# Softmax denominators: tile pairs added by DMA, fewer sums on TensorE

## The diff under test

The sums of tiles 9, 11 and 12 leave TensorE; tiles 14 and 15 stay there. Four pairs of slots, (2, 3), (5, 6), (8, 9) and (11, 12), are merged by a DMA that GpSimd issues and that adds the second slot to the first in SBUF, 1 MB each, after the values product has read the first. GpSimd then adds the first slot of each pair, out of order, so it makes nine additions a task in place of ten. ScalarE waits for the merge before it writes the second slot again.

```diff
-    BY_PE = [9, 11, 12, 14, 15]
-    BY_POOL = [k for k in range(KT) if k not in BY_PE]
+    BY_PE = [14, 15]
+    MERGED = [(2, 3), (5, 6), (8, 9), (11, 12)]
+    BY_POOL = [0, 1, 4, 2, 7, 5, 10, 8, 13, 11]
+    MERGE_AFTER = {1: 0, 3: 1, 4: 2, 6: 3}
...
                         old = (kt - RING) % KT
+                        of = g if kt >= RING else g - 1
+                        for p, (first, second) in enumerate(MERGED):
+                            if j == 0 and old == second and of >= 0:
+                                act.wait_ge(sem(f"merged{p}"), 16 * (of + 1))
                         if j == 0 and old in BY_POOL:
...
                 def turn(g):
                     acc = prob_sum[:, g % 2, :]
+
+                    def made(kt):
+
+                        s = (seq_last if g == TASKS - 1 else seq).index(("scores", kt, QB - 1))
+                        pool.wait_ge(sem("unit_emptied"), QB + NU * g + s + 1)
+
                     for n in range(1, len(BY_POOL)):
                         kt = BY_POOL[n]
-                        s = (seq_last if g == TASKS - 1 else seq).index(("scores", kt, QB - 1))
-                        pool.wait_ge(sem("unit_emptied"), QB + NU * g + s + 1)
+                        made(kt)
+                        for p, (first, second) in enumerate(MERGED):
+                            if kt == first:
+                                pool.wait_ge(sem(f"merged{p}"), 16 * (g + 1))
                         other = probs[:, BY_POOL[0] % RING, :] if n == 1 else acc
                         pool.tensor_tensor(acc, other, probs[:, kt % RING, :], ALU.add)\
                             .then_inc(sem("pool_added"), 1)
                         if n == OUT_AFTER and g:
                             normalise(g - 1)
+                        if n in MERGE_AFTER:
+                            p = MERGE_AFTER[n]
+                            first, second = MERGED[p]
+                            made(second)
+                            pool.wait_ge(sem("pv_done"), KT * g + first + 1)
+                            pool.dma_start(probs[:, first % RING, :], probs[:, second % RING, :],
+                                           accum_op=ALU.add).then_inc(sem(f"merged{p}"), 16)
                         pool.wait_ge(sem("pool_added"), NADD * g + n)
```

## The computation

```python
q = q.reshape(b, t, h, dh).transpose(0, 2, 1, 3)
k = k.reshape(b, t, h, dh).transpose(0, 2, 1, 3)
v = v.reshape(b, t, h, dh).transpose(0, 2, 1, 3)
attn = jnp.einsum('bhqd,bhkd->bhqk', q, k) * scale
attn = jax.nn.softmax(attn, axis=-1)
attn_out = jnp.einsum('bhqk,bhkd->bhqd', attn, v)
```

## Baseline

| | before |
|---|---|
| median of three runs, us | 1815.0 (1814.57 to 1817.21) |
| profiled execution, us | 1817.48 |
| its span, us | 1815.7 |
| TensorE busy, us (share of the span) | 1663.6 (92%) |
| VectorE busy | 1245.1 (69%) |
| ScalarE busy | 905.9 (50%) |
| GpSimd busy | 992.8 (55%) |
| TensorE busy from 1215 to 1710 us | 491.93 of 495.00 |
| GpSimd busy from 1215 to 1710 us | 425.39 of 495.00 |
| one addition on GpSimd, mean ns | 4583 |
| ones-matmuls of `sums`, instructions and mean ns | 600, 592 |

### One profiled run, no edit

One profiled execution on the slowest core, in us unless ns is written; L12 is line 12 of the kernel. 1 busy time (PEld: TensorE's weight loads), 2 busy tenths in 40 slices (PEclk: granted clock), 3 DMA queues, 4 the chain that ended last, 5 costly groups with the idle time before them and its releaser, 6 DMA issues. The chain is left out here.

```text
span 1815.7 us, 31193 instructions
## 1 busy us (share of the span) xinstructions
PE 1663.6 (92%) x11848; PEld 1077.6 (59%) x11848; DVE 1245.1 (69%) x3015; ACT 905.9 (50%) x1778; POOL 992.8 (55%) x495
## 2 busy tenths in 40 slices
PE   2799999999999999984499999999999999999966
PEld 2588878887788888763254445445445444554325
DVE  3467777677777776654697778777787777787204
ACT  2345454454444554432036666666666666666630
POOL 6743333333333300000038998888988888988860
PEclk9799999999999998996569999999999999999978
DMA  4313333333223221213541035221242323221039
GB/s 80 36 21 82 74 75 74 86 71 71 70 53 73 63 71 60 70 59 105 123 93 35 14 71 117 47 65 42 58 95 47 69 63 65 62 47 30 1 119 359
DMA packets 150468, 132.35 MB, mean 73 GB/s; under 512 B 88252, under 2 KB 116976, under 8 KB 147056
## 3 DMA queue, kind: packets, MB, share of 16 engines
q1 hardware_dynamic: 131696, 110.78, 23.6%
q0 software_dynamic: 9216, 11.16, 5.2%
q10 hardware_dynamic: 9408, 8.43, 1.3%
HBM read 73.69 MB, written 56.36 MB: 72 GB/s over the span
## 5 line engine op out<-in xcount | busy, mean ns | idle before, releaser
L1408 DVE TENSOR_REDUCE part_max<-ab 128x1 f32<-128x512 f32 x960 | 594.6, 683 | 171.5 <-PE ab L1230 169.8
L1362 ACT ACTIVATE probs<-ab 128x512 f32<-128x512 f32 x960 | 498.1, 602 | 290.2 <-PE ab L1297 288.2
L1390 POOL TENSOR_TENSOR prob_sum<-prob_sum,probs 128x2048 f32<-128x2048 f32 x135 | 618.7, 4583 | 9.5
L121 POOL DMA_INDIRECT emb<-in_emb,idx_blk x256 | 245.5, 959 | 358.4 <-PE tb L430 251.4
L1230 PE MATMUL ab<-ks,qs 96*128 96x512 f32 x960 | 401.5, 431 | 35.3 <-DMA ks<-scr_hi 33.2
L1297 PE MATMUL ab<-qs,ks 98*128 98x512 f32 x960 | 403.0, 426 | 4.8 <-ACT probs L1362 4.7
L1297 PEld LDWEIGHTS ab<-qs,ks 98*128 98x128 f32 x960 | 181.0, 190 | 244.2 <-ACT probs L1362 106.1
L1261 PE MATMUL ab<-probs,vs 128*32 128x512 f32 x1920 | 255.7, 604 | 0.0
L1230 PEld LDWEIGHTS ab<-ks,qs 96*128 96x128 f32 x960 | 190.3, 199 | 88.5 <-issue 34.7
L1390 POOL TENSOR_TENSOR prob_sum<-probs 128x2048 f32<-128x2048 f32 x15 | 68.7, 4581 | 177.3 <-ACT probs L1362 177.3
L371 POOL TENSOR_SCALAR resid<-h,res_scale,shift 128x256 f32<-128x256 f32 x64 | 39.5, 628 | 198.9 <-DVE shift L859 198.4
(11 more groups left out here) (182 smaller groups left out, 2775.9 us busy)
## 6 DMA issues: line engine op xcount, KB each, us to landing
ks<-scr_hi SPq DMA_DIRECT2D x68, 256.0 KB, 4.7
scr_hi<-hi SPq DMA_DIRECT2D x52, 256.0 KB, 3.4
scr_lo<-lo SPq DMA_DIRECT2D x52, 256.0 KB, 3.7
ks<-scr_lo SPq DMA_DIRECT2D x34, 256.0 KB, 4.1
vs<-scr_v SPq DMA_DIRECT2D x136, 64.0 KB, 4.1
scr_resid<-resid SPq DMA_DIRECT2D x16, 512.0 KB, 2.6
scr_v<-v SPq DMA_DIRECT2D x32, 256.0 KB, 3.1
res<-scr_resid SPq DMA_DIRECT2D x16, 512.0 KB, 7.4
```

Of the source, the lines that this page charges most:

```text
L121: pool.indirect_dma_start(emb[:, par, tile, ECOL[i]:ECOL[i + 1]], None, tables[i], bass.IndirectOffsetOnAxis(ap=idx_blk[:, par, i, tile:ti ...
L1362: act.activation(probs[:, kt % RING, j * 512:j * 512 + 512], score_bank[i % 3][:, :], ACT.Exp, scale=SCALE).then_inc(sem("unit_emptied"), 1)
L1390: pool.tensor_tensor(acc, other, probs[:, kt % RING, :], ALU.add)\
L1408: dve.tensor_reduce(part_max[:, r % 2, qt, j:j + 1], max_bank[i % 3][:, :], AX.X, ALU.max)\
```

## A guess before measuring

TensorE was taken to set the pace: three sums of about 0.85 us fewer per task give 36 us over fourteen tasks, less about 3 us lost in the fifteenth, from 1815.0 us to 1782 us, range 1776 to 1845 us.

## On the chip

Faster: a run takes 1.6% less time than it did.

The changed kernel took 1787.36 us (median of four runs, 1785.85 to 1789.99) beside 1816.11 us for the kernel before (median of four, 1814.57 to 1817.54): ratio 0.9843, 95% interval 0.9826 to 0.9860. It is faster by 28.75 us. One more run of the kernel before stands behind 1816.11 us than behind the 1815.0 us from which the forecast started.

The account below looks back on a forecast made before the run.

Parts of the forecast that it names:

- The price of a sum: TensorE steps of four heads' key tile: 3.93 us with ones-matmuls, 3.07 us without, so about 0.85 us a sum.
- The fourteen full tasks: Three sums fewer on TensorE per task save 2.55 us of a 54.70 us period, 36 us in fourteen tasks.
- GpSimd off the path: GpSimd is idle for 7.03 us of each period; its additions and normalisation take the other 47.67 us.
- One addition against four issues: On GpSimd, four issues at 1.0 to 1.3 us cancel one addition of about 4.65 us; work stays 47 to 48 us.
- The order of the additions: GpSimd's merged tile 8 addition must end before the next task's tile 0 exponentials; some 2 us slack if landing within 7 us.
- The landing of 1 MB: Each merge's transfer inside SBUF was estimated to land in 7 to 10 us, just inside the slack.
- the danger that the forecast named: Merges take 13 us or more, GpSimd and ScalarE wait, tasks lengthen some 4 us: 1840 us; chance of slower 0.32.
- The last task: Fifteenth task, shorter steps, ended by GpSimd: nothing back and a loss of about 3 us from added waits.

## Review

### Why the prediction was right

Main cause. The kernel is faster because TensorE, which is busy almost without a gap in the fourteen full tasks (435.00 of 435.00 us before, 433.74 after, from 1215 to 1650 us; the fifteenth and last task has no maxima of a following task beside it), makes three sums fewer in each, and GpSimd and the DMA queues take them over without becoming the slowest. Putting three sums back into the changed kernel, and nothing else, took it from 1787.36 us to 1821.74 us, and lengthened the fourteen full tasks by 36.14 us. Taking the merges out, and nothing else, left those tasks as they were (732.38 us beside 731.12 us).

- The price of a sum. The forecast read 0.85 us from two neighbouring steps, one with a sum and one without. The three sums put back cost 0.83 us each over the first thirteen tasks. The records of those matmuls would have misled: the eight of a sum are 592 ns each, and their group, which covers 1.04 us, starts before the group ahead of it has ended. Only the distance between steps tells what they add.
- The fourteen full tasks. Forecast 36 us less; the profile shows 34.41 us less (765.53 to 731.12 us), which is 0.82 us a sum: the price was read a little high, and why single steps show more than the whole stays open. The merges are not the reason. With the three sums put back the first thirteen tasks took 710.34 us beside 710.18 us before; only in the fourteenth did TensorE, after a wait of 1.39 us for a load, run at a granted clock of 0.50 for a while, which the kernel before, with the same wait, did not.
- GpSimd off the path. The forecast took this from GpSimd's 7.03 us of idle time per task. The kernel before with one addition less kept 54.66 us a task beside 54.68 us, which shows it.
- One addition against four issues. The forecast had 1.0 to 1.3 us an issue, to cancel one addition, and 47 to 48 us of work in a task. An issue held GpSimd 0.59 us and the addition behind it read 0.3 us longer, so about 0.9 us; GpSimd's busy time, 17.1 us less with 15 additions of 4.58 us fewer, leaves 0.86 us for each of the 60 issues. Between two first additions 52.21 us apart GpSimd worked 46.2 us. So the issues were sized too high, in the direction that helped.
- The order of the additions. The forecast named the deadline, the addition of merged tile 8 ahead of the exponentials of the next task's tile 0, and counted 2 us of slack, a little over 3 with what ScalarE can spare. The margin was about 4 us in one task and 1.0 us in the tightest, so it held, and narrowly.
- The landing of 1 MB. The forecast said 7 to 10 us; the median was 7.6 us, single ones 6.9 to 11.3 us. GpSimd waited 14.5 us in all for merges before its additions. The profile also puts 4.6 us of ScalarE's idle time down to GpSimd, but in four spells of 1.05 to 1.35 us, where about 1.0 us before a tile is usual, so no wait for a slot is shown. One more transfer of 1 MB ahead of each merge raised the median to 10.1 us, each full task by 3.85 us and the time to 1848.56 us, so the danger that the forecast named was real and close: it gave 4 us a task and 1840 us for merges of 13 us or more. Such a one did come (12.9 us, behind which TensorE stood for 5.36 us), but the median was 10.1 us; the run also added an issue of 0.6 us per merge, and doesn't part the two. In the last task one merge took 16.8 us, and that task 8.63 us more. The Trainium skill, page "DMA: Bandwidth & Descriptors", section "Anatomy of one DMA — SWDGE (gpsimd) path", fits a transfer issued by GpSimd as about 2.0 us plus its bytes over 436 GB/s, which for 1 MB makes an estimate of 4.4 us. The plain copy of 1 MB to DRAM in the run with the second transfer agrees (4.6 us); the accumulating one inside SBUF took 7.6 us when alone in its queue, so here the measurement decides; why it took longer stays open.
- The last task. The forecast expected nothing back and a loss of 3 us; it lost 2.90 us (52.45 to 55.35 us). GpSimd ends it: TensorE waited 10.19 us for its last addition. With the merges left out the last task took 51.61 us, so they cost it 3.7 us. They don't cost more because without them GpSimd stood idle for 4.21 us before its second addition, until ScalarE had made tile 4; with them it issues a merge in that time.
- What is left of the difference. The forecast was 33 us less, the profiled spans differ by 31.6 us, and the medians by 28.75 us. The profile shows 1.38 us more behind the stage and 1.47 us less ahead of it; the remaining 2.9 us lie between the profiled executions (1817.48 and 1785.85 us) and the medians: the profiled execution of the changed kernel is the fastest of its four. The cause of this scatter stays open.

### What to carry to other kernels

Price work taken off the bottleneck engine by the distance between like steps with and without it, not by its records. Before moving work to an engine with idle time, lay its new order against the deadlines of the buffers, and give the longest landing, not the median, its place there. Stages with another bottleneck (here the last task) pay for the helper and get nothing.

### What the runs showed of the hardware

- Accumulating 1 MB from SBUF into SBUF landed in 7.6 us, a plain copy of 1 MB from SBUF to DRAM in 4.6 us. Between 1215 and 1650 us the mean share of the DMA engines was 0.68 in the changed kernel and 0.28 without the merges, and TensorE was busy 433.74 and 433.25 of the 435.00 us: the traffic took nothing from it.
- A stall can cost more than its length. After 5.36 us of waiting in the kernel with the second transfer, a group of eight values matmuls took 1.94 us in place of 1.07 us. In the changed kernel, after 10.19 us of waiting, the final sum also took 1.94 us; the windows of the changed kernel ahead of the wait and at the final sum (us, busy time by engine, then granted clock, DMA share, GB/s) show why:

```profile
1700.00:1708.00 8.00, 7.43 (x49) 2.59 (x53) 0.00 (x0) 5.53 (x11) 8.00 (x3) 1.00 0.94 281
1719.60:1721.60 2.00, 1.92 (x8) 0.18 (x8) 0.00 (x0) 0.00 (x0) 0.00 (x0) 0.50 0.00 0
```

  The granted clock is 1.00 while TensorE is busy and 0.50 after it has waited: 2.4 and 1.2 GHz. The Trainium skill, page "TensorE: Matmul & The Clock Gate", section "Part 1: The HAM clock gate", says that the clock is set by how busy the engine has recently been; this trace agrees.
- Not every wait does this. After 1.39 us of waiting for the same load the granted clock stayed at 1.00 in the kernel before and fell to 0.50 soon after in the kernel with three sums put back, where the group of eight values matmuls took 1.93 us in place of 1.06 us.
